# Attention scores: the last 64 channels of both halves of the heads in one set of quarter products, the mixing bias outside the contraction

## The chip, the cores and the metric

The kernel runs on one core of a Trainium2 chip. What counts is the device time of one execution in microseconds (us), as the median of several runs; lower is better.

## The reference, cut to what matters

The layer pools pairs of frames, runs an attention whose score matrices are mixed across heads before and after the softmax, and then a mixture of 16 experts with a shared expert. There are 64 sequences of 62 tokens with 192 channels, 12 heads of 16 channels. The change touches the third and fourth of these lines:

```python
qkv = (x @ w_qkv + b_qkv).reshape(Bq, Nq, 3, H, D).transpose(2, 0, 3, 1, 4)
q, k, v = (qkv[0] * SCALE, qkv[1], qkv[2])
attn = jnp.einsum('bhnd,bhmd->bhnm', q, k)
attn = jnp.einsum('bhnm,hg->bgnm', attn, w_l) + b_l[None, :, None, None]
attn = jax.nn.softmax(attn, axis=-1)
attn = jnp.einsum('bhnm,hg->bgnm', attn, w_w) + b_w[None, :, None, None]
out = jnp.einsum('bhnm,bhmd->bnhd', attn, v).reshape(Bq, Nq, Cq)
return out @ w_proj + b_proj
```

Scores and mixing are one product: for each mixed head g the kernel scales every channel of the keys by w_l of that channel's head and g, and contracts the queries with that over all 192 channels.

## The kernel before, in words

Attention takes two sequences at a time (a tile, 124 tokens); there are 32 tiles. The five engines run the same software pipeline, written out by hand: in step i each engine works on pieces of tiles i-2 to i+3 in the order of its own function `step`, and semaphores tie the engines together. Each engine executes strictly what its `step` lists, so an instruction that waits holds up all that stands behind it there. After the 32 tiles come the shared expert, the routing and the 16 experts, which the change doesn't touch.

In a tile, the scores of the 12 mixed heads lie in two banks of PSUM, `ps_s[0]` for heads 0 to 5 and `ps_s[1]` for 6 to 11 (b=0 and b=1 below). The queries of the two sequences (s=0 and s=1) are the weights, and their results go to partitions 0 to 63 and 64 to 125. `qT` and `ks` hold the first 128 channels at index 0 and the last 64 (`REM`) at index 1. Row 64 of index 1 is a row of ones in `qT` and the bias b_l in `ks`: the bias is a 65th channel of the contraction. `mixed_scores(p, b)` makes the products of one bank: 128 channels and then 65 channels, for each sequence.

The keys are scaled by VectorE (`scaled_keys`, 128 channels, L865) and by GpSimd (`remaining_keys`, 64 channels, L535). From the scores on, a tile goes this way: VectorE takes the negated maximum of each bank (`greatest`, L880). ScalarE exponentiates bank 0 head by head with the maximum as bias (`exponentials_by_head`, L674), and after VectorE has added the maximum to bank 1 (`shifted`, L888), the whole of bank 1 in one instruction (`exponentials_at_once`, L681). Behind this joint exponential stand on ScalarE the copy of `hn2T` (L699), for which TensorE's pooling product with `w_tok_sb` waits, and the copies of keys and queries (`kT`, `qT`) of the next tile. VectorE goes on with the sums (L936), the probabilities (L942) and the next keys.

## Time and profile before

| | us |
|---|---|
| median of 3 runs | 866.22 |
| lowest and highest | 864.69 and 870.28 |
| the profiled execution, its own time | 866.01 |
| span of its trace, first to last instruction | 864.2 |

The trace shows the profiled execution alone; 1.8 us of its time lie outside the span. Times within it count from the span's start. A matmul of 32-bit floats appears as two passes, each with a weight load of its own.

### The profile page before, as it was taken

The page shows a single profiled execution, that of the slowest core. Times are in us where ns is not written, and L with a number is a line of the kernel's source. Part 1 is how long each engine was busy: PE and PEld are TensorE (multiplying, and loading weights), DVE is VectorE, ACT ScalarE, POOL GpSimd, SP SyncE. Part 2 cuts the span into 40 slices and gives each one's busy share as a digit, 9 for nine tenths or more (in the row PEclk, how much of TensorE's full clock was granted, in tenths as well). Part 3 has the DMA queues.
Part 4 walks back from the last instruction along what each step waited for, and adds up shares of the span by engine and source line. Part 5 has one row for each costly group of instructions (what it writes and reads, how often), then busy time and mean ns, then how long its engine had stood idle before and what let it go on. Part 6 is the DMA issues. An engine that isn't in the chain of part 4 may idle for free.

```text
span 864.2 us, 16104 instructions
## 1 busy us (share of the span) xinstructions
PE 830.3 (96%) x4994; PEld 640.1 (74%) x4994; DVE 646.0 (75%) x1377; ACT 414.8 (48%) x1196; POOL 472.5 (55%) x389
## 2 busy tenths in 40 slices
PE   8899999999999999999999979999999999999993
PEld 6566666666666666656565758888888888888883
DVE  4878888888888888827777347778777888888852
ACT  2556666666666666531101235555555555555530
POOL 3656666666666666600000322677776777767754
PEclk9999999999999999999999989999999999999997
DMA  4621111111111111000101165666666666666422
GB/s 100 153 56 46 46 47 46 46 47 46 47 46 46 46 47 28 12 14 22 33 18 36 32 143 122 138 138 138 139 141 146 144 147 145 146 144 144 88 28 22
DMA packets 70671, 68.60 MB, mean 79 GB/s; under 512 B 34318, under 2 KB 58639, under 8 KB 70608
## 3 DMA queue, kind: packets, MB, share of 16 engines
q1 hardware_dynamic: 29442, 54.82, 23.0%
q0 software_dynamic: 40960, 12.99, 10.8%
q8 instruction: 32, 0.52, 0.3%
q14 instruction: 31, 0.25, 0.1%
q10 hardware_dynamic: 206, 0.01, 0.0%
HBM read 55.08 MB, written 12.44 MB: 78 GB/s over the span
## 4 chain that ended last, share of the span: by engine, by line
PE 88%; DVE 3%; DMA 2%; issue 2%; ACT 2%; POOL 1%; SPq 1%; POOLq 0%; DVEq 0%; ACTq 0%
PE bank L1281 59%; PE bank L1611 8%; PE bank L1404 7%; PE bank L1613 4%; PE bank L1412 3%; PE bank L1565 1%; DMA raw_in<-in_w_rem 1%; PE bank L1287 1%; PE bank L1341 1%; ACT oT L732 1%; DMA xp_in<-in_xp 1%; PE bank L1420 1%; PE bank L1553 1%; PE bank L1373 1%; POOL out_h L625 0%
## 5 line engine op out<-in xcount | busy, mean ns | idle before, releaser
L625 POOL DMA_INDIRECT out_h<-base,idx_s x64 | 141.8, 2216 | 78.5 <-DVE base L1211 47.5
L795 ACT ACTIVATE silu<-bank 128x496 f32<-128x496 f32 x96 | 56.1, 585 | 131.1 <-PE bank L1281 130.5
L1219 DVE TENSOR_TENSOR act_sh<-silu,bank 128x496 f32<-128x496 f32 x96 | 64.3, 670 | 61.5 <-PE bank L1281 51.6
L1611 PE MATMUL bank<-w_down,act_hi 128*124 128x384 f32 x360 | 102.9, 356 | 0.0
L1281 PE MATMUL bank<-ks,qT 128*64 128x372 f32 (+3 forms) x512 | 94.4, 488 | 2.0 <-issue 1.8
L535 POOL TENSOR_TENSOR ks<-kT,mix_in 64x1488 f32<-64x1488 f32 x32 | 85.3, 2667 | 16.4 <-ACT kT L705 16.2
L1613 PE MATMUL bank<-w_down,act_lo 128*124 128x192 f32 x360 | 90.3, 251 | 0.0
L606 POOL DMA_INDIRECT xg<-rows_scratch,idx_g x56 | 73.4, 1311 | 29.4 <-issue 26.9
L1281 PE MATMUL bank<-x_hi,w_hi 128*128 128x496 f32 x192 | 76.2, 397 | 1.9 <-DVE act_sh L1219 1.9
L1281 PE MATMUL bank<-x_hi,w_lo 128*128 128x496 f32 x192 | 75.0, 391 | 0.0
L1281 PE MATMUL bank<-x_rem,w_hi 128*128 128x496 f32 x192 | 74.7, 389 | 0.0
L1281 PE MATMUL bank<-x_lo,w_hi 128*128 128x496 f32 x192 | 74.6, 389 | 0.0
L1281 PE MATMUL bank<-x_rem,w_lo 128*128 128x496 f32 x192 | 74.1, 386 | 0.0
L590 POOL DMA_INDIRECT xg<-rows_scratch,idx_all x8 | 10.6, 1326 | 111.0 <-issue 111.0
L802 ACT CAST act_hi<-act_sh 128x496 fp32r<-128x496 f32 x96 | 57.7, 601 | 25.9 <-DVE act_sh L1219 25.9
L1404 PE MATMUL bank<-vs,probT 128*64 128x192 f32 (+1 forms) x768 | 69.4, 330 | 0.0
L370 POOL TENSOR_TENSOR vs<-v_sb,mix_out 128x1152 f32<-128x1152 f32 x32 | 69.4, 2168 | 0.0
L1613 PEld LDWEIGHTS bank<-w_down,act_lo 128*124 128x124 f32 x360 | 67.5, 187 | 0.5
L1226 DVE TENSOR_TENSOR act_lo<-act_sh,act_hi 128x496 fp32r<-128x496 f32 x96 | 64.5, 673 | 4.2 <-ACT act_hi L802 0.9
L1611 PEld LDWEIGHTS bank<-w_down,act_hi 128*124 128x124 f32 x360 | 66.3, 184 | 0.5
L1404 PEld LDWEIGHTS bank<-vs,probT 128*64 128x64 f32 (+1 forms) x768 | 51.1, 136 | 14.3 <-issue 7.2
L1151 DVE TENSOR_TENSOR w_lo<-raw_in,w_hi 128x768 fp32r<-128x768 f32 x64 | 60.6, 951 | 1.3 <-ACT w_hi L770 1.3
(174 smaller groups left out, 1893.0 us busy)
## 6 DMA issues: line engine op xcount, KB each, us to landing
raw_in<-in_w_main SPq DMA_DIRECT2D x16, 768.0 KB, 5.6
raw_in<-in_w_rem SPq DMA_DIRECT2D x32, 384.0 KB, 7.4
raw_down<-in_wd SPq DMA_DIRECT2D x16, 576.0 KB, 4.9
xT_in<-in_xT SPq DMA_DIRECT2D x32, 186.0 KB, 2.5
xp_in<-in_xp SPq DMA_DIRECT2D x32, 186.0 KB
rows_scratch<-row SPq DMA_DIRECT2D x32, 100.8 KB
out_h<-base SPq DMA_DIRECT2D x8, 372.0 KB
out_h<-base,idx_s POOLq DMA_INDIRECT x64, 6.9
```

Source lines behind the costliest of these rows:

```text
L370: return eng.tensor_tensor(vs[p][:, s, 0:PAIRS, :].rearrange("p j (g d) -> p j g d", d=HD), values.rearrange("p (g d) -> p g d", d=HD).uns ...
L535: pool.tensor_tensor(ks[p][0:REM, 1], kT[p][:].unsqueeze(1).to_broadcast([REM, HEADS, TT]), mix_in[0:REM, 1, :].unsqueeze(2).to_broadcast( ...
L606: pool.indirect_dma_start(out=xg[p][:, j, :], out_offset=None, in_=rows_dram, in_offset=bass.IndirectOffsetOnAxis(ap=idx_g[p][:, j:j + 1]. ...
L625: pool.indirect_dma_start(out=out_rows, out_offset=bass.IndirectOffsetOnAxis(ap=idx_s[p][:, j:j + 1].bitcast(U32), axis=0), in_=yo[p][:, j ...
L802: nc.scalar.copy(act_hi[p][:, f, :], act_full[f % 2]).then_inc(act_hi_ready, 1)
L1151: dve.tensor_tensor(w_lo[p][:, m, half, :], raw_in[:, m, half, :], w_hi[p][:, m, half, :].bitcast(F32), ALU.subtract).then_inc(w_lo_ready, 1)
L1219: dve.tensor_tensor(act_full[f % 2], silu[f % 2][:], ps_u[f % 2][:, 0:CAP], ALU.mult).then_inc(act_ready, 1)
L1226: dve.tensor_tensor(act_lo[p][:, f, :], act_full[f % 2], act_hi[p][:, f, :].bitcast(F32), ALU.subtract).then_inc(act_lo_ready, 1)
L1281: ins = nc.tensor.matmul(out, lhsT, rhs, start=(n == 0), stop=(n == len(pairs) - 1))
L1404: ins = nc.tensor.matmul(ps_o[at, :], probT[p][:, j, at], vs[p][:, s, j, :], start=(j == 0), stop=(j == PAIRS - 1))
L1611: nc.tensor.matmul(ps_y[j % 2][0:SLOTS, 0:2 * C], act_hi[p][:, f, slots], w_down[p][:, f].rearrange("p a c -> p (a c)"), start=(f == 0), s ...
L1613: ins = nc.tensor.matmul(ps_y[j % 2][0:SLOTS, C:2 * C], act_lo[p][:, f, slots], w_down[p][:, f, 0, :], start=False, stop=(f == FC_EXP - 1))
```

## The change: what it does

The products over the last 64 channels are made for both banks in one set of four, `other_scores`: bank 0 takes its 64 channels from partitions 0 to 63, bank 1 from partitions 64 to 127, so that with the two sequences each product has 64 rows and 64 (or 62) columns of the array. For this, `kT` and the second part of `qT` are copied twice by ScalarE, and GpSimd's scaled keys are 128 partitions by 6 heads instead of 64 by 12. The first 128 channels are made by `main_scores`, for bank 0 ahead of that set and for bank 1 behind the transposes of `hn`. The bias b_l leaves the contraction. Two small operations for each bank take its place: `below` is the negated maximum of the unbiased scores minus b_l, `exp_bias` is `below` plus b_l. GpSimd makes them for bank 0 at the head of its step (`first_bias`), and ScalarE's exponentials wait for it. VectorE makes them for bank 1, around the normalisation of `row`.

```diff
             def remaining_keys(t, p):
...
-                pool.tensor_tensor(ks[p][0:REM, 1], kT[p][:].unsqueeze(1).to_broadcast([REM, HEADS, TT]),
-                                   mix_in[0:REM, 1, :].unsqueeze(2).to_broadcast([REM, HEADS, TT]),
+                pool.tensor_tensor(ks[p][:, 1, 0:HALF], kT[p][:].unsqueeze(1).to_broadcast([MAIN, HALF, TT]),
+                                   mix_in[:, 1, 0:HALF].unsqueeze(2).to_broadcast([MAIN, HALF, TT]),
                                    ALU.mult).then_inc(ks1_ready, 1)
 
+            def first_bias(t, p):
+
+                if t == 0:
+                    pool.wait_ge(mix_in_loaded, 16 * MIX_LOADS)
+                pool.wait_ge(max_ready, 2 * upto(t, -1) + 1)
+                pool.tensor_tensor(below[0][:], minus_max[p][:, 0:HALF], bl_all[:, 0:HALF],
+                                   ALU.subtract).then_inc(below0_ready, 1)
+                pool.wait_ge(below0_ready, upto(t, 0))
+                pool.tensor_tensor(exp_bias[p][:, 0:HALF], below[0][:], bl_all[:, 0:HALF],
+                                   ALU.add).then_inc(bias0_ready, 1)
+
             def step(i, par):
+                if live(i, 0):
+                    first_bias(i, par)
...
             def exponentials_by_head(t, p):
 
-                act.wait_ge(max_ready, 2 * upto(t, -1) + 1)
+                act.wait_ge(bias0_ready, upto(t, 0))
...
-                    nc.scalar.copy(kT[p][:], ps_qk[REM:MAIN, 2, :]).then_inc(k_ready, 1)
+                    for half in range(2):
+                        ins = nc.scalar.copy(kT[p][half * REM:(half + 1) * REM], ps_qk[REM:MAIN, 2, :])
+                    ins.then_inc(k_ready, 1)
...
-                    nc.scalar.mul(qT[p][0:REM, 1], ps_qk[0:REM, 2, :], float(HD) ** -0.5).then_inc(q_ready, 1)
+                    for half in range(2):
+                        ins = nc.scalar.mul(qT[p][half * REM:(half + 1) * REM, 1], ps_qk[0:REM, 2, :],
+                                            float(HD) ** -0.5)
+                    ins.then_inc(q_ready, 1)
...
-                    dve.wait_ge(mix_in_loaded, 16 * (KC + 1))
-                    dve.tensor_copy(ks[p][REM:REM + 1, 1], bl_row[REM:REM + 1, :].unsqueeze(2)
-                                    .to_broadcast([1, HEADS, TT]))
+                    dve.wait_ge(mix_in_loaded, 16 * MIX_LOADS)
...
-                dve.memset(qT[p][REM:REM + 1, 1], 1.0).then_inc(const_dve, 1)
...
             def shifted(t, p):
 
-                dve.wait_ge(max_ready, 2 * upto(t, 0))
-                dve.tensor_tensor(scores, scores, minus_max[p][:, HALF:HEADS].unsqueeze(2)
+                dve.wait_ge(below1_ready, upto(t, 0))
+                dve.tensor_tensor(exp_bias[p][:, HALF:HEADS], below[1][:], bl_all[:, HALF:HEADS],
+                                  ALU.add).then_inc(bias1_ready, 1)
+                dve.wait_ge(bias1_ready, upto(t, 0))
+                dve.tensor_tensor(scores, scores, exp_bias[p][:, HALF:HEADS].unsqueeze(2)
...
                     greatest(par, 1)
+                    dve.wait_ge(max_ready, 2 * upto(i, 0))
+                    dve.tensor_tensor(below[1][:], minus_max[par][:, HALF:HEADS], bl_all[:, HALF:HEADS],
+                                      ALU.subtract).then_inc(below1_ready, 1)
...
+            def main_scores(p, b):
+
                 for s in range(SEQS):
-                    rows = slice(0, SECOND) if s == 0 else slice(WIN, TT)
-                    keys = slice(s * WIN, (s + 1) * WIN)
-                    at = slice(0, SECOND) if s == 0 else slice(SECOND, SP_)
-                    ins = product(ps_s[b][at, 0:HALF * WIN].rearrange("p (g m) -> p g m", m=WIN), [
-                        (qT[p][:, 0, rows], ks[p][:, 0, g0:g0 + HALF, keys]),
-                        (qT[p][0:REM + 1, 1, rows], ks[p][0:REM + 1, 1, g0:g0 + HALF, keys])])
-                ins.then_inc(s_mm, 1)
+                    rows, keys, at = of_sequence(s)
+                    ins = nc.tensor.matmul(ps_s[b][at, 0:HALF * WIN].rearrange("p (g m) -> p g m", m=WIN),
+                                           qT[p][:, 0, rows], ks[p][:, 0, HALF * b:HALF * (b + 1), keys],
+                                           start=(b == 0), stop=(b == 1))
+                return ins
+
+            def other_scores(p):
+
+                for s in range(SEQS):
+                    rows, keys, at = of_sequence(s)
+                    for b in range(2):
+                        part = slice(b * REM, (b + 1) * REM)
+                        ins = nc.tensor.matmul(ps_s[b][at, 0:HALF * WIN].rearrange("p (g m) -> p g m", m=WIN),
+                                               qT[p][part, 1, rows], ks[p][part, 1, 0:HALF, keys],
+                                               start=(b == 1), stop=(b == 0))
+                return ins
...
-                    pe.wait_ge(ks1_ready, upto(t, 0))
                     count_ge(pe, prob_ready, upto(t, -1))
-                    mixed_scores(p, 0)
+                    main_scores(p, 0)
+                    pe.wait_ge(ks1_ready, upto(t, 0))
+                    other_scores(p).then_inc(s_mm, 1)
...
                 if live(i, 0):
-                    mixed_scores(par, 1)
+                    main_scores(par, 1).then_inc(s_mm, 1)
```

On TensorE a step of the middle of attention began like this before, from the scores to the keys and queries of the next tile; in each pair of rows for one sequence the first product is the 128 channels, the second the 65:

```order
L1281 MATMUL bank_1<-ks,qT 64x372 [waits ks1_ready,prob_ready,ks0_ready,q_ready]
L1281 MATMUL bank_1<-ks,qT 64x372
L1281 MATMUL bank_1<-ks,qT 62x372 x2
L1341 MATMUL bank<-ident,hn 96x124 [waits pool_tanh,hn_ready]
L1341 MATMUL bank<-ident,hn 96x124
L1281 MATMUL bank_1<-ks,qT 64x372 x2
L1281 MATMUL bank_1<-ks,qT 62x372 x2
L1281 MATMUL bank<-hnT,w_qkv_sb 128x124 [waits ks0_ready,k_ready,gate_tanh,q_ready,hnT_ready]
```

The same place on TensorE in the changed kernel (L1334 is `main_scores`, L1345 `other_scores`):

```order
L1334 MATMUL bank_1<-ks,qT 64x372 [waits prob_ready,ks0_ready,q_ready]
L1334 MATMUL bank_1<-ks,qT 62x372
L1345 MATMUL bank_1<-ks,qT 64x372 [waits ks1_ready]
L1345 MATMUL bank_1<-ks,qT 64x372
L1345 MATMUL bank_1<-ks,qT 62x372 x2
L1390 MATMUL bank<-ident,hn 96x124 [waits pool_tanh,hn_ready]
L1390 MATMUL bank<-ident,hn 96x124
L1334 MATMUL bank_1<-ks,qT 64x372
L1334 MATMUL bank_1<-ks,qT 62x372
L1315 MATMUL bank<-hnT,w_qkv_sb 128x124 [waits ks0_ready,k_ready,gate_tanh,q_ready,hnT_ready]
```

All the products over the last channels now stand ahead of the transposes of `hn`, behind a wait of their own, and two instead of four products stand behind the transposes.

On GpSimd the step of a tile in the middle read like this before:

```order
L544 TENSOR_TENSOR rstd_1<-stats,minus_half 124x1 [waits hn2_ready,var2_ready]
L554 TENSOR_TENSOR dT<-xT_in 96x248 [waits xT_loaded0,pool_mm]
L560 TENSOR_TENSOR diff<-xp_in 124x192 [waits pool_seq,xp_loaded0]
L535 TENSOR_TENSOR ks<-kT,mix_in 64x1488 [waits s_mm,k_ready]
L370 TENSOR_TENSOR vs<-v_sb,mix_out 128x1152 [waits o_mm,v_ready]
```

The same step on GpSimd in the changed kernel (L551 and L554 are `first_bias`, L564 is the `rstd` that was L544):

```order
L551 TENSOR_TENSOR below<-minus_max,bl_all 126x6 [waits max_ready]
L554 TENSOR_TENSOR exp_bias<-below,bl_all 126x6 [waits below0_ready]
L564 TENSOR_TENSOR rstd_1<-stats,minus_half 124x1 [waits hn2_ready,var2_ready]
L574 TENSOR_TENSOR dT<-xT_in 96x248 [waits xT_loaded0,pool_mm]
L580 TENSOR_TENSOR diff<-xp_in 124x192 [waits pool_seq,xp_loaded0]
L542 TENSOR_TENSOR ks<-kT,mix_in 128x744 [waits s_mm,k_ready]
L377 TENSOR_TENSOR vs<-v_sb,mix_out 128x1152 [waits o_mm,v_ready]
```

Two small operations, the second waiting for the first, stand at the head of GpSimd's step, ahead of the `rstd` that VectorE's `row` needs.

On VectorE the part of a step from the maximum of bank 1 to the sums read like this before:

```order
L880 TENSOR_REDUCE minus_max<-bank_1 126x6 [waits s_mm]
L853 TENSOR_SCALAR row<-h_all,stats,rstd_1 124x192 [waits rstd2_ready,row_stored1,hn2T_mm]
L888 TENSOR_TENSOR bank_1<-bank_1,minus_max 126x372 [waits max_ready]
L936 TENSOR_REDUCE ssum<-bank_1 126x6 [waits exp_done]
L939 RECIPROCAL ssum<-ssum 126x12 [waits sum_ready]
```

The same part on VectorE in the changed kernel:

```order
L908 TENSOR_REDUCE minus_max<-bank_1 126x6 [waits s_mm]
L957 TENSOR_TENSOR below<-minus_max,bl_all 126x6 [waits max_ready]
L884 TENSOR_SCALAR row<-h_all,stats,rstd_1 124x192 [waits rstd2_ready,row_stored1,hn2T_mm]
L916 TENSOR_TENSOR exp_bias<-below,bl_all 126x6 [waits below1_ready]
L919 TENSOR_TENSOR bank_1<-bank_1,exp_bias 126x372 [waits bias1_ready]
L970 TENSOR_REDUCE ssum<-bank_1 126x6 [waits exp_done]
```

One small operation has come between the maximum and `row`, and one between `row` and the addition to bank 1; each waits for the result of a VectorE operation before it.

## Rows read from the trace of the kernel before

**Rows 1.** The page, part 1: busy time, share of the span, instructions.

```profile
PE 830.3 (96%) x4994; PEld 640.1 (74%) x4994; DVE 646.0 (75%) x1377; ACT 414.8 (48%) x1196; POOL 472.5 (55%) x389
```

**Rows 2.** Chain that ended last, 190 to 230 us: start, us, what.

```profile
207.79 2.32 PE bank L1281 x12
...
218.60 2.33 PE bank L1281 x12
```

**Rows 3.** Timeline of one step, first part: start, us, instruction, [idle before, releaser].

```profile
208.63 1.48 PE L1281 MATMUL bank<-ks,qT 128*64 128x372 f32 x8
...
210.04 0.42 PE L1341 MATMUL bank<-ident,hn 124*96 124x124 f32 x2
210.28 0.53 DVE L880 TENSOR_REDUCE minus_max<-bank 126x6 f32<-126x372 f32 x1
210.39 1.48 PE L1281 MATMUL bank<-ks,qT 128*64 128x372 f32 x8
...
210.72 0.17 DVE L847 BATCH_NORM_AGGREGATE stats<-stats 124x2 f32<-124x6 f32 x1
...
210.90 0.29 ACT L674 ACTIVATE bank<-bank,minus_max 126x62 f32<-126x62 f32 x1
210.93 0.15 DVE L849 TENSOR_SCALAR stats<-stats 124x1 f32<-124x1 f32 x1
...
211.16 0.55 POOL L544 TENSOR_TENSOR rstd<-stats,minus_half 124x1 f32<-124x1 f32 x1 [2.07 <-DVE stats L849]
...
211.93 0.55 DVE L880 TENSOR_REDUCE minus_max<-bank 126x6 f32<-126x372 f32 x1 [0.53 <-PE bank L1281]
...
212.36 0.30 ACT L674 ACTIVATE bank<-bank,minus_max 126x62 f32<-126x62 f32 x1
...
213.26 0.47 ACT L681 ACTIVATE bank<-bank 126x372 f32<-126x372 f32 x1 [0.48 <-DVE bank L888]
...
213.65 0.36 ACT L699 COPY hn2T<-bank 96x248 f32<-96x248 f32 x1
213.75 0.54 DVE L936 TENSOR_REDUCE ssum<-bank 126x6 f32<-126x372 f32 x1 [0.53 <-ACT bank L681]
```

**Rows 4.** Timeline of the same step, second part.

```profile
214.16 0.89 PE L1281 MATMUL bank<-w_tok_sb,dT 96*124 96x192 f32 x4
...
214.49 0.25 ACT L708 ACTIVATE qT<-bank 64x124 f32<-64x124 f32 x1
...
215.44 1.70 DVE L865 TENSOR_TENSOR ks<-bank,mix_in 128x1488 f32<-128x1488 f32 x1
...
219.45 0.54 PE L1281 MATMUL bank<-ks,qT 128*64 128x372 f32 x2
```

**Rows 5.** Instructions of L1281 from 209 to 210 us: ns min/median/max, starts, forms.

```profile
L1281 PE MATMUL bank<-ks,qT x8: 473/476/527, 208.6 to 209.6; 128*64 128x372 f32 x2, 128*62 128x372 f32 x2, 65*64 65x372 f32 x2, 65*62 65x372 f32 x2
```

**Rows 6.** GpSimd's groups by line and shape: count, busy us, mean ns, idle before.

```profile
L554 POOL TENSOR_TENSOR dT<-xT_in 96x248 f32<-96x248 f32 x32 | 22.6, 707 | 9.7 <-DMA xT_in<-in_xT 9.6
L560 POOL TENSOR_TENSOR diff<-xp_in 124x192 f32<-124x192 f32 x32 | 19.0, 595 | 38.4 <-DMA xp_in<-in_xp 38.4
L544 POOL TENSOR_TENSOR rstd<-stats,minus_half 124x1 f32<-124x1 f32 x32 | 17.5, 548 | 74.9 <-DVE stats L849 74.9
...
L519 POOL MEMSET minus_half<- 124x1 f32 x1 | 0.1, 102 | 0.0
```

**Rows 7.** Chain that ended last, 0 to 66 us: start, us, what.

```profile
26.51 0.45 DVE ks L860
26.96 1.69 issue
...
56.43 0.42 PE bank L1341 x2
```

**Rows 8.** Chain that ended last, 330 to 372 us.

```profile
350.86 0.35 PE bank L1341 x2
...
364.65 0.47 DVE bank L888
```

More of the change, by code:

```diff
@@ L49 @@
 CONSTS = 4
+MIX_LOADS = 4
 IN_PIECES, DOWN_PIECES = 4, 2
@@ L159, in audio_tower @@
         mix_in = sb("mix_in", [MAIN, 2, HEADS], scope=att)
[L160 removed]
+        bl_all = sb("bl_all", [SP_, HEADS], scope=att)
         minus_half = sb("minus_half", [TT, 1], scope=att)
@@ L173, in audio_tower @@
         qT = [sb(f"qT{p}", [MAIN, 2, TT], scope=att) for p in range(2)]
-        kT = [sb(f"kT{p}", [REM, TT], scope=att) for p in range(2)]
+        kT = [sb(f"kT{p}", [2 * REM, TT], scope=att) for p in range(2)]
         ks = [sb(f"ks{p}", [MAIN, 2, HEADS, TT], scope=att) for p in range(2)]
@@ L181, in audio_tower @@
         vs = [sb(f"vs{p}", [VR, SEQS, PAIRS, C], scope=att) for p in range(2)]
+        below = [sb(f"below{b}", [SP_, HALF], scope=att) for b in range(2)]
+        exp_bias = [sb(f"exp_bias{p}", [SP_, HEADS], scope=att) for p in range(2)]
         minus_max = [sb(f"minus_max{p}", [SP_, HEADS], scope=att) for p in range(2)]
@@ L278, in audio_tower @@
         max_ready = sem("max_ready")
+        below0_ready = sem("below0_ready")
+        below1_ready = sem("below1_ready")
+        bias0_ready = sem("bias0_ready")
+        bias1_ready = sem("bias1_ready")
         shift_ready = sem("shift_ready")
@@ L651, in _, with spread_mix @@
         def _(act):
-            for k, first, last in ((0, 0, MAIN), (1, MAIN, C)):
-                heads = slice(first // HD, last // HD)
-                act.dma_start(mix_in[0:last - first, k, :], w_l[heads, :].unsqueeze(1)
-                              .to_broadcast([(last - first) // HD, HD, HEADS])).then_inc(mix_in_loaded, 16)
-            act.dma_start(bl_row[REM:REM + 1, :], b_l).then_inc(mix_in_loaded, 16)
+            def spread_mix(rows, k, heads, columns):
+                count = heads.stop - heads.start
+                act.dma_start(mix_in[rows, k, 0:columns.stop - columns.start], w_l[heads, columns].unsqueeze(1)
+                              .to_broadcast([count, HD, columns.stop - columns.start])).then_inc(mix_in_loaded, 16)
+            spread_mix(slice(0, MAIN), 0, slice(0, MAIN // HD), slice(0, HEADS))
+            for half in range(2):
+                spread_mix(slice(half * REM, (half + 1) * REM), 1, slice(MAIN // HD, HEADS),
+                           slice(half * HALF, (half + 1) * HALF))
+            act.dma_start(bl_all[:], b_l.to_broadcast([SP_, HEADS])).then_inc(mix_in_loaded, 16)
             act.wait_ge(const_pool, CONSTS)
-            act.wait_ge(const_dve, 11)
+            act.wait_ge(const_dve, 9)
             nc.scalar.activation(first_tanh[:], minus_half[:], ACT.Tanh)
@@ L669, in exponentials_by_head @@
             def exponentials_by_head(t, p):
-                act.wait_ge(max_ready, 2 * upto(t, -1) + 1)
+                act.wait_ge(bias0_ready, upto(t, 0))
                 for h in range(HALF):
                     scores = ps_s[0][0:SP_, h * WIN:(h + 1) * WIN]
-                    nc.scalar.activation(scores, scores, ACT.Exp, bias=minus_max[p][:, h:h + 1],
+                    nc.scalar.activation(scores, scores, ACT.Exp, bias=exp_bias[p][:, h:h + 1],
                                          accum_out=ssum[p][:, h:h + 1])
@@ L704, in step @@
                     count_ge(act, ks1_ready, upto(t, -2))
-                    nc.scalar.copy(kT[p][:], ps_qk[REM:MAIN, 2, :]).then_inc(k_ready, 1)
+                    for half in range(2):
+                        ins = nc.scalar.copy(kT[p][half * REM:(half + 1) * REM], ps_qk[REM:MAIN, 2, :])
+                    ins.then_inc(k_ready, 1)
                     count_ge(act, s_mm, 2 * upto(t, -2))
                     nc.scalar.mul(qT[p][:, 0], ps_qk[:, 0, :], float(HD) ** -0.5)
-                    nc.scalar.mul(qT[p][0:REM, 1], ps_qk[0:REM, 2, :], float(HD) ** -0.5).then_inc(q_ready, 1)
+                    for half in range(2):
+                        ins = nc.scalar.mul(qT[p][half * REM:(half + 1) * REM, 1], ps_qk[0:REM, 2, :],
+                                            float(HD) ** -0.5)
+                    ins.then_inc(q_ready, 1)
                 if live(i, 1):
@@ L1274, in _ @@
         def _(pe):
-            pe.wait_ge(const_dve, 11)
+            pe.wait_ge(const_dve, 9)
             pe.wait_ge(const_pool, CONSTS)
@@ L1288, in busy, with of_sequence @@
                                      ident[:].unsqueeze(1).to_broadcast([128, 2, 128]), start=True, stop=True)
-            def mixed_scores(p, b):
-                g0 = HALF * b
-                for s in range(SEQS):
-                    rows = slice(0, SECOND) if s == 0 else slice(WIN, TT)
-                    keys = slice(s * WIN, (s + 1) * WIN)
-                    at = slice(0, SECOND) if s == 0 else slice(SECOND, SP_)
-                    ins = product(ps_s[b][at, 0:HALF * WIN].rearrange("p (g m) -> p g m", m=WIN), [
-                        (qT[p][:, 0, rows], ks[p][:, 0, g0:g0 + HALF, keys]),
-                        (qT[p][0:REM + 1, 1, rows], ks[p][0:REM + 1, 1, g0:g0 + HALF, keys])])
-                ins.then_inc(s_mm, 1)
+            def of_sequence(s):
+                rows = slice(0, SECOND) if s == 0 else slice(WIN, TT)
+                at = slice(0, SECOND) if s == 0 else slice(SECOND, SP_)
+                return rows, slice(s * WIN, (s + 1) * WIN), at
+            def main_scores(p, b):
+                for s in range(SEQS):
+                    rows, keys, at = of_sequence(s)
[12 more added lines that the diff above has]
+                return ins
             def shared_in(g, n, b, f, w, banks, done):
```

5 lines of the change are left out of this document (2 added, 3 removed).

## The prediction

> **What bounds the kernel now.** The changed lines run only in attention, so I read the page for the balance of the engines, the chain of waits for what a step of attention costs, and the timeline of one step for what is late in it. The page has TensorE busy in 96% of the span [rows 1], and the chain of the middle of attention runs almost wholly over TensorE, one step every 218.60 - 207.79 = 10.81 us [rows 2]. From this one would say that TensorE's time is the kernel's time, and that whatever is saved there is saved at the end. The timeline shows that it is closer than that. VectorE waits twice in a step, 0.53 us for the second score set and 0.53 us for the joint exponential, and otherwise works or waits for its own results [rows 3]. Behind the joint exponential, at 213.26, comes ScalarE's copy of hn2T at 213.65, and TensorE's pooling product, which waits for that copy, begins at 214.16, 0.15 us after the copy ends (213.65 + 0.36) [rows 3, 4]. TensorE's own work before it is done at nearly the same time. So a second chain is as long as TensorE's: scores, maximum on VectorE, exponentials on ScalarE, copy, pooling product, and from there 219.45 - 214.16 = 5.29 us of TensorE to the next scores [rows 4]. A saving on TensorE counts only as far as this chain gets shorter too, and the change puts new links into it.
>
> **TensorE's part.** A score set is eight passes that last 1.48 us from the first start to the last end [rows 3]; four shapes with two passes each [rows 5]. Two sequences run side by side (eight passes of 0.475 us would be 3.8 us one behind another), so it is four pairs. A pass lasts about 0.475 us and the first 0.05 more [rows 5], so the last pair starts 1.48 - 0.475 = 1.00 after the first; I take 0.36 for the first distance and 0.32 for the two others. A set then holds the array for 1.00 + 0.32 = 1.32 us, and two sets for 2.64. Between the last pass of the first set (208.63 + 1.32 = 209.95) and the transposes at 210.04 lie 0.09 us: the price of turning from half-width products to whole-width ones [rows 3]. After the change there are two main sets of two pairs (0.36 + 0.32 = 0.68 each), one more turn (0.09), and the quarter set: 0.36 + 0.32 if all four quarters run side by side, and some 0.04 to start four. Sum 0.68 + 0.09 + 0.72 + 0.68 = 2.17, a saving of 0.47 us a step on TensorE. No row shows two products in different halves of the rows, so the ends are this and a quarter set of twice the passes, 0.64 us more, which would be 0.17 slower than before. I take the lower end, because halves of the columns do run side by side here [rows 5]. The Trainium skill (TensorEngine Tiling (Array Packing), section Key Properties) has different tiles work in parallel, rows as well as columns; no run here shows it for rows.
>
> **When the maxima can start.** Bank 0 is complete only with the quarter set: 0.68 + 0.09 + 0.36 + 0.04 + 0.475 = 1.64 us after the start, against 1.48 before. VectorE began its maximum at 210.28 although the set ended at 208.63 + 1.48 = 210.11 (at bank 1 it needed 0.06: 210.39 + 1.48 to 211.93), so 0.11 of the 0.16 is covered [rows 3]; 0.05 later remain. Bank 1 is complete some 0.47 earlier, which takes away nearly all of VectorE's wait of 0.53 for it.
>
> **The bias of bank 0.** Before, ScalarE began the first exponential 0.09 us after the maximum (210.28 + 0.53 to 210.90) [rows 3]. Now two GpSimd operations of 6 columns lie between. GpSimd is idle there for 2.07 us [rows 3], so nothing is ahead of them; behind them `rstd` slips, for which VectorE's row waits, but by the sum below it is ready when VectorE gets there. A wait of GpSimd on VectorE costs 0.08 (210.93 + 0.15 to 211.16), a chained one 0.04 as on VectorE (210.72 + 0.17 to 210.93) [rows 3]. With P for one of the operations the first exponential starts 0.08 + P + 0.04 + P + 0.09 = 0.21 + 2P after the maximum, 0.12 + 2P later than before. P has no row. Two operations with two full inputs take 707 ns for 248 columns and 595 ns for 192, which is 2.0 ns a column, and leaves 0.22 us for 6 [rows 6]. The operation of one column takes 0.548, but it is a power; filling one column takes 0.10 [rows 6]. These are the ends; I take 0.25, near the two operations of the same kind and a little up, because the line through them rests on 56 columns. The Trainium skill (GPSIMD Engine Reference, section Elementwise — side-by-side cycle accounting) gives about 2.6 cycles an element, which the 2.0 ns agree with; an estimate from its figure at 1.2 GHz would be P = 0.19 and, by the rule below, a step 0.12 us shorter than with 0.25.
>
> The cover: the six heads follow one another by (212.36 - 210.90) / 5 = 0.29, so the last leaves at 212.65, and the joint exponential began only at 213.26, when VectorE's addition was done [rows 3]. 0.61 us are free. The joint exponential is later by 0.05 + 0.12 + 2P - 0.61 = 2P - 0.44: 0.06 us at P = 0.25, and no change at all at P = 0.22.
>
> **The bias of bank 1.** VectorE gets two operations of about 0.155 each (the smallest it has take 0.15 and 0.17), and two more waits for its own result at 0.04; it mostly starts an operation some 0.08 ahead of the end of the one before, which these two links lose [rows 3]. That is 0.195 twice, 0.39 us a step, against the 0.47 to 0.53 that its wait for bank 1 shrinks. So the addition to bank 1 ends where it did or 0.1 earlier, and the exponentials of bank 0 are the later of the two. It also sets a floor: with P near zero, VectorE's round is 10.81 - 0.53 + 0.39 = 10.67, because the 0.53 behind the addition (the joint exponential itself) stays.
>
> **Edits at nothing.** ScalarE's second copies of kT and of the last queries, at most 0.25 us each, come ahead of the keys' start: the queries were there at 214.49 + 0.25 = 214.74, VectorE came to the keys at 215.44, so 0.70 us cover 0.50 [rows 4]. If they didn't, the keys would wait for the rest. GpSimd's keys have half the columns and end earlier; TensorE was not waiting for them. One more small load at the start is needed only at the first keys.
>
> **The ends of attention.** Two operations for the ones in qT are left out ahead of TensorE's first work: 0.4 less, an estimate from VectorE's smallest operations (0.15) with a gap each [rows 3]. The copy of the bias row for the second tile stood in the chain with 0.45 + 1.69 = 2.14: 2.0 less, with nought as the other end, since a transfer follows in this stretch that may not come sooner [rows 7]. In the last tile nothing overlaps, and the chain goes through VectorE's addition [rows 8]: 0.4 more. Together -2.0.
>
> **The sum.** Between the transposes at 56.43 and those at 350.86 lie 294.4 / 10.81 = 27 steps [rows 7, 8]. 27 x 0.06 = 1.6, less 2.0: 866.0 - 0.4 = **865.6 us**, made on the profiled execution (866.01), which lies 0.2 from the median. The ends of P: at the floor 27 x (-0.14) - 2.0 = -5.8, so 860.2; at 0.548 27 x 0.66 - 2.0 = 15.8, so 881.8. Without the 2.0 at the ends, each is that much higher.
>
> **The rivals.**
> 1. *The saving on TensorE shows in full*, because the chain over the maxima has more slack than I read: 27 x (-0.47) - 2.0 = -14.7, so 851.3. For it speaks the chain of waits, which hardly leaves TensorE [rows 2]; against it VectorE's floor of 10.67.
> 2. *GpSimd's detour is dear* (slower): the first exponential waits for two operations, and from P = 0.22 up each 0.1 us of P costs 27 x 0.2 = 5.4 us; beyond P = 0.42 the kernel is over 1% slower, up to 881.8. The power operation speaks for it, the fit against [rows 6].
> 3. *The quarters don't run four at a time* (slower): the set lasts 0.64 longer, the maximum of bank 0 comes that much later with nothing left to cover it: 27 x 0.70 - 2.0 = 16.9, so 882.9. No row speaks against it.
> 4. *Products start strictly in the written order*: each pass would then wait for the one before it in its quarter, and the last of the quarter set start 0.96 later: 27 x 1.02 - 2.0 = 25.5, so 891.5. Before, the order was sequence 0 with 128 and 65 channels and then sequence 1, and a set took 1.48 us, which four pairs fill [rows 3, 5]; in strict order sequence 1 could only begin with the last passes of sequence 0. The Trainium skill (TensorE: Matmul & The Clock Gate, section The mechanism) states this strict order; the trace disagrees with it for halves of the columns.
>
> **Chances.** The two chains level as summed (862 to 870) 0.53; at or near the floor (860 to 862) 0.15; rival 1 0.08; rival 2 (870 to 882) 0.12; rival 3 0.10; rival 4 0.02. The range 858 to 882 leaves out rivals 1, 4 and most of 3, just under 0.2. What a measurement of this kernel can tell from no change is about 1%, 857.6 to 874.9. Faster by more: rival 1 and a little of the floor, 0.10. Slower: rivals 3 and 4 and over half of 2, 0.20. Within: 0.70.
>
> **What the profile after would show.** Right: score passes in a step 2.2 us in all, a GpSimd operation of 126x6 at 0.2 to 0.3 us, the first exponential some 0.6 us after the maximum, the joint exponential directly behind the sixth head with no wait for VectorE, TensorE waiting some 0.5 us a step ahead of the pooling product, and a step of 10.7 to 11.0 us. Wrong: quarter passes that start 0.3 us apart (rival 3), GpSimd at 0.5 us (rival 2), or TensorE still without a wait and a step of 10.3 us (rival 1).

## The result and the profile after

The changed kernel takes 872.35 us (median of 7 runs, 870.0 to 874.91) against 866.95 for the kernel before (7 runs, 863.85 to 870.28). The ratio is 1.0064, with a 95% interval of 1.0042 to 1.0086: 0.6% slower, 5.4 us, where 0.05% faster was forecast. The time lies inside the range of 858 to 882. The profiled execution of the changed kernel took 872.35 us with a span of 870.3.

The page of the changed kernel, part 1 (busy time, share of the span, instructions), to be held against [rows 1], and the first line of part 4, the share of each engine in the chain that ended last:

```profile
PE 820.5 (94%) x4994; PEld 624.3 (72%) x4994; DVE 664.5 (76%) x1437; ACT 434.3 (50%) x1260; POOL 445.5 (51%) x453
...
PE 72%; DVE 11%; issue 6%; ACT 4%; DMA 3%; POOL 1%; SPq 1%; POOLq 0%; DVEq 0%; ACTq 0%
```

TensorE has 9.8 us less to do, and the time rose. In the middle of attention the chain of waits shows what took its place (start, us, what), here from one `row` to the next:

```profile
212.75 0.37 DVE row L884
...
213.22 0.57 DVE bank L919
...
214.19 0.38 ACT hn2T L725
...
214.70 0.89 PE bank L1315 x4
...
220.06 0.77 PE bank L1334 x4
220.84 0.83 PE bank L1345 x8
...
221.69 0.10 DVE minus_max L908
...
222.83 0.52 DVE minus_max L908
...
223.92 0.37 DVE row L884
```

Before, this chain was almost wholly TensorE's [rows 2]. Now it leaves TensorE at the end of the scores, runs through VectorE's two maxima, `row` and the addition to bank 1 (L919), and comes back over the copy of hn2T to the pooling product (L1315). In the step before, from the `row` at 201.42 to the one at 212.75, it stays on VectorE for the whole round but for one exponential. Of the two chains of the prediction the second has become the longer one. From one `row` to the next it is 223.92 - 212.75 = 11.17 us, against 10.81 for a step before. The median of all steps in the middle of attention is 11.17, too.

The timeline of one step (start, us, instruction, idle before and its releaser) answers to [rows 3]:

```profile
219.99 0.84 PE L1334 MATMUL bank<-ks,qT 128*64 128x372 f32 x4
...
220.77 0.85 PE L1345 MATMUL bank<-ks,qT 64*64 64x372 f32 x8
...
221.55 0.42 PE L1390 MATMUL bank<-ident,hn 124*96 124x124 f32 x2
221.69 0.55 DVE L908 TENSOR_REDUCE minus_max<-bank 126x6 f32<-126x372 f32 x1
...
221.90 0.84 PE L1334 MATMUL bank<-ks,qT 128*64 128x372 f32 x4
...
222.32 0.20 POOL L551 TENSOR_TENSOR below<-minus_max,bl_all 126x6 f32<-126x6 f32 x1 [2.05 <-DVE minus_max L908]
...
222.60 0.20 POOL L554 TENSOR_TENSOR exp_bias<-below,bl_all 126x6 f32<-126x6 f32 x1
...
222.67 1.60 PE L1315 MATMUL bank<-hnT,w_qkv_sb 97*128 97x124 f32 x12
222.75 0.55 POOL L564 TENSOR_TENSOR rstd<-stats,minus_half 124x1 f32<-124x1 f32 x1
222.79 0.55 DVE L908 TENSOR_REDUCE minus_max<-bank 126x6 f32<-126x372 f32 x1
222.89 0.29 ACT L700 ACTIVATE bank<-bank,exp_bias 126x62 f32<-126x62 f32 x1 [0.52 <-POOL exp_bias L554]
...
223.27 0.71 POOL L574 TENSOR_TENSOR dT<-xT_in 96x248 f32<-96x248 f32 x1
223.37 0.63 DVE L957 TENSOR_TENSOR below<-minus_max,bl_all 126x6 f32<-126x6 f32 x1
...
224.21 0.16 DVE L916 TENSOR_TENSOR exp_bias<-below,bl_all 126x6 f32<-126x6 f32 x1
...
224.34 0.30 ACT L700 ACTIVATE bank<-bank,exp_bias 126x62 f32<-126x62 f32 x1
...
224.40 0.55 DVE L919 TENSOR_TENSOR bank<-bank,exp_bias 126x372 f32<-126x372 f32 x1
...
224.99 0.47 ACT L707 ACTIVATE bank<-bank 126x372 f32<-126x372 f32 x1 [0.23 <-DVE bank L919]
...
225.87 0.89 PE L1315 MATMUL bank<-w_tok_sb,dT 96*124 96x192 f32 x4 [0.45 <-ACT hn2T L725]
```

Nearly everything is where the prediction put it, and one line is not: VectorE's `below` (L957), an operation on six columns, lasts 0.63 us where 0.155 was forecast. It begins 0.10 after GpSimd's `dT` (223.27; the difference of two frames, for a later tile) and ends at 224.00, 0.02 after `dT` does (223.27 + 0.71 = 223.98). Its twin on VectorE, `exp_bias` (L916), starts when GpSimd is idle and takes 0.16. All executions of `below` in the middle of attention (ns min/median/max, first and last start, shapes):

```profile
L957 DVE TENSOR_TENSOR below<-minus_max,bl_all x21: 166/627/682, 66.7 to 290.4; 126x6 f32<-126x6 f32 x21
```

The smallest, 166 ns, belongs to the two of these tiles in which `dT` began after `below`; there it met the operations behind `below` instead. In the kernel before `dT` had the same length [rows 6], but ran in another place. Its timeline in the step of [rows 3]:

```profile
211.68 0.71 POOL L554 TENSOR_TENSOR dT<-xT_in 96x248 f32<-96x248 f32 x1
...
212.39 0.37 DVE L853 TENSOR_SCALAR row<-h_all,stats,rstd 124x192 f32<-124x192 f32 x1
```

There VectorE's only operation beside `dT` was a maximum that reads PSUM, and `row` began as `dT` ended. In five steps between 100 and 300 us it was otherwise: `dT` came late, in three of them for want of its input, and `row` ran beside it. In the longest of these meetings `row` took 0.70 us instead of 0.37 and ended 0.11 after `dT`:

```profile
146.99 0.71 POOL L554 TENSOR_TENSOR dT<-xT_in 96x248 f32<-96x248 f32 x1 [0.54 <-DMA xT_in<-in_xT]
147.11 0.70 DVE L853 TENSOR_SCALAR row<-h_all,stats,rstd 124x192 f32<-124x192 f32 x1
```

That step took 11.13 us instead of 10.82. So the trace of the kernel before already held the collision that the change then brought into nearly every step.

In the changed kernel the maximum of bank 1 starts 222.79 - 219.99 = 2.80 us after the first scores, 0.50 earlier than the 211.93 - 208.63 = 3.30 of before [rows 3], and `below` follows it. `dT` starts 223.27 - 219.99 = 3.28 after them instead of 211.68 - 208.63 = 3.05, mostly since two GpSimd operations now stand ahead of `rstd` and `dT` (without them, in experiment 3, it is 3.12). So `dT` has just begun when the new VectorE operation comes.

### The profile page after: what moved, and what is told of

Same layout as the page of the kernel before. It is cut to its first block, busy times and chain, and to the rows that moved or that the text cites. A ratio compares the mean times of both kernels' runs of the same rounds, so it can differ in the third digit from the quotient of the medians.

```text
span 870.3 us, 16263 instructions
## 1 busy us (share of the span) xinstructions
PE 820.5 (94%) x4994; PEld 624.3 (72%) x4994; DVE 664.5 (76%) x1437; ACT 434.3 (50%) x1260; POOL 445.5 (51%) x453
## 4 chain that ended last, share of the span: by engine, by line
PE 72%; DVE 11%; issue 6%; ACT 4%; DMA 3%; POOL 1%; SPq 1%; POOLq 0%; DVEq 0%; ACTq 0%
PE bank L1315 42%; PE bank L1660 8%; PE bank L1453 6%; PE bank L1662 4%; PE bank L1345 3%; PE bank L1461 2%; PE bank L1334 2%; DVE minus_max L908 2%; DVE bank L919 2%; DMA xp_in<-in_xp 2%; DMA raw_in<-in_w_rem 1%; PE bank L1614 1%; DVE row L884 1%; ACT oT L763 1%; ACT hn2T L725 1%
## 5 line engine op out<-in xcount | busy, mean ns | idle before, releaser
L1315 PE MATMUL bank<-x_hi,w_hi 128*128 128x496 f32 x192 | 76.3, 398 | 5.9 <-DVE act_sh L1253 5.7
L1315 PE MATMUL bank<-x_hi,w_lo 128*128 128x496 f32 x192 | 75.0, 391 | 0.0
L1315 PE MATMUL bank<-x_rem,w_hi 128*128 128x496 f32 x192 | 74.7, 389 | 0.0
L1315 PE MATMUL bank<-x_lo,w_hi 128*128 128x496 f32 x192 | 74.6, 389 | 0.0
L1315 PE MATMUL bank<-x_rem,w_lo 128*128 128x496 f32 x192 | 74.3, 387 | 0.0
L700 ACT ACTIVATE bank<-bank,exp_bias 126x62 f32<-126x62 f32 x192 | 55.1, 289 | 19.2 <-POOL exp_bias L554 19.1
L542 POOL TENSOR_TENSOR ks<-kT,mix_in 128x744 f32<-128x744 f32 x32 | 45.7, 1429 | 30.3 <-ACT kT L732 30.3
```

The source lines that it names most:

```text
L1315: ins = nc.tensor.matmul(out, lhsT, rhs, start=(n == 0), stop=(n == len(pairs) - 1))
```

## The experiments

The theory after this reading, called the port theory: a VectorE operation that reads two operands from SBUF (where the tiles lie, apart from the scores in PSUM), or that goes from SBUF to SBUF as `row` does, cannot run while GpSimd works on SBUF, and what the change lost is this collision. Two rivals: the two GpSimd operations delay the exponentials by more than the 0.61 us of cover (detour theory), and VectorE's two new operations with their waits are simply too long (link theory). The kernel before took 865.61 us beside experiments 1 to 4, 866.32 beside 5 to 8 and 864.97 beside 9; "step" is the median from one tile's first scores to the next's in the middle of attention, 10.82 in the kernel before and 11.17 in the changed one.

**1. Both pairs out.** The bias of both banks is the negated maximum alone; `b_l` is left out of the scores.

```
-                if live(i, 0):
-                    first_bias(i, par)
...
-                dve.tensor_tensor(exp_bias[p][:, HALF:HEADS], below[1][:], bl_all[:, HALF:HEADS],
-                                  ALU.add).then_inc(bias1_ready, 1)
...
-                    dve.tensor_tensor(below[1][:], minus_max[par][:, HALF:HEADS], bl_all[:, HALF:HEADS],
-                                      ALU.subtract).then_inc(below1_ready, 1)
...
```

> Leaves out b_l altogether (a constant over the keys, which the softmax takes out again): neither pair of small operations, the negated maximum itself is the bias. Port theory (VectorE's subtraction for bank 1 cannot run beside a GpSimd operation: 0.17 us alone, 0.63 beside dT): the links go, TensorE's saving of 0.47 us shows, a step of 10.35 us against 10.82 before and 11.17 after, 27 x -0.47 = -12.7, and -4 in the first four steps as in the changed kernel: about 850 us. Rival, that the quarter products themselves cost (a later maximum of bank 0): a step of 10.8 and 862 us.

Measured 857.09 us, ratio 0.9886 (0.9845 to 0.9926), a step of 10.62. Faster, but the step misses the expected 10.35 by 0.27. The reason is in its chain of waits, 190 to 222 us:

```profile
204.03 0.65 DVE row L881
...
214.75 0.66 DVE row L881
```

`row` takes 0.65 to 0.66 here and 0.37 in the changed kernel: without VectorE's pair `row` comes earlier and meets `dT`. The collision has moved, not gone. Experiment 5 tests this.

**2. VectorE's pair out, GpSimd's left.** The bias of bank 1 is the negated maximum, that of bank 0 is computed as in the changed kernel; nothing else changes against it.

```
-                dve.tensor_tensor(exp_bias[p][:, HALF:HEADS], below[1][:], bl_all[:, HALF:HEADS],
-                                  ALU.add).then_inc(bias1_ready, 1)
...
-                    dve.tensor_tensor(below[1][:], minus_max[par][:, HALF:HEADS], bl_all[:, HALF:HEADS],
-                                      ALU.subtract).then_inc(below1_ready, 1)
...
```

> VectorE's pair for bank 1 is left out (the maximum itself is added), GpSimd's pair for bank 0 stays. Port theory: the addition comes some 0.8 us earlier and the joint exponential waits only for the sixth head, 0.35 us earlier than after the change: a step of 10.8 us, 863 us. Detour theory (the wait of the exponentials for GpSimd costs the time): a step stays at 11.17 us, 872 us.

Measured 863.92 us, ratio 0.9988 (0.9963 to 1.0013), a step of 10.84. The whole loss is gone with GpSimd's detour still in place, so the detour theory falls as the cause of it. The collision isn't gone here either: `row` meets `dT` and takes 0.64 us (mean). But from 200 to 225 us the chain of waits doesn't go through `row`; it goes over GpSimd's pair (0.20 and 0.21) and the six heads.

**3. GpSimd's pair out, VectorE's left.**

```
-                if live(i, 0):
-                    first_bias(i, par)
...
-                act.wait_ge(bias0_ready, upto(t, 0))
+                act.wait_ge(max_ready, 2 * upto(t, -1) + 1)
```

> GpSimd's pair for bank 0 is left out (the maximum itself is the bias of the exponentials), VectorE's pair stays. Port theory: GpSimd's rstd and dT come 0.2 to 0.45 us earlier, so VectorE's subtraction still waits for the end of dT and ends only some 0.15 us earlier: a step of 11.0 us, 868 us. Detour theory: the step falls to 10.8 us or less, 862 us.

Measured 865.59 us, ratio 1.001 (0.9985 to 1.0035), a step of 11.01. `dT` starts 3.12 us after the first scores (median) instead of 3.28, and `below`, which then meets less of it, takes 470 ns (median) instead of 627. Less of a collision, and a step between those of the changed kernel and of experiment 2.

**4. dT moved behind the bias.** Everything of the change stays; GpSimd's `dT` waits until VectorE's pair is done.

```
                 if live(i, 3):
...
+                    if live(i, 0):
+                        pool.wait_ge(bias1_ready, upto(i, 0))
                     pool.wait_ge(xT_loaded[p], loaded_of(t, p))
```

> All the arithmetic of the changed kernel; GpSimd begins dT only after VectorE's second small operation for bank 1. Port theory: the subtraction takes 0.17 us in every step instead of 0.63, the addition comes 0.46 us earlier, the joint exponential waits for the sixth head: a step of 10.8 us, 863 us. Link theory (two more chained operations cost VectorE their time whatever runs beside them) and detour theory: a step stays at 11.17 us, 872 us.

Measured 862.9 us, ratio 0.9964 (0.9943 to 0.9985), a step of 10.85. VectorE's groups by line and shape from 100 to 300 us (count, busy us, mean ns, idle before):

```profile
L886 DVE TENSOR_SCALAR row<-h_all,stats,rstd 124x192 f32<-124x192 f32 x18 | 6.8, 379 | 0.0
...
L959 DVE TENSOR_TENSOR below<-minus_max,bl_all 126x6 f32<-126x6 f32 x18 | 3.0, 167 | 0.6
L918 DVE TENSOR_TENSOR exp_bias<-below,bl_all 126x6 f32<-126x6 f32 x18 | 2.8, 157 | 0.0
```

The same two VectorE operations with the same waits take 0.167 and 0.157 us, and the step is 0.32 shorter. The link theory falls. Against the changed kernel that is 27 x 0.32 = 8.6 us, and the two ratios differ by 0.0100, 8.7 us of 866. The chain of waits now goes where the prediction had it, over GpSimd's pair and the six heads, directly into the joint exponential (L709):

```profile
206.46 0.20 POOL below L551
...
206.74 0.21 POOL exp_bias L554
...
207.03 1.87 ACT bank L702 x12
208.90 0.37 ACT bank L709
```

**5. Both pairs out, dT behind row.** Experiment 1, also without `b_l` in the scores, with the `dT` of GpSimd's step held until VectorE has done `row`.

```
+                    if live(i, -2):
+                        pool.wait_ge(hn2_ready, upto(i - 2, 0))
                     pool.wait_ge(xT_loaded[p], loaded_of(t, p))
```

> As e1 (b_l left out), and GpSimd begins dT only after VectorE's row. Port theory: in e1 it was row that ran beside dT, in 0.66 us instead of 0.37; without that the addition comes 0.28 us earlier and the step falls from 10.62 to 10.35 us, 25 x 0.27 = 7 less: 850 us. Rival, that 10.62 is VectorE's or TensorE's own round: row is shorter, the step stays at 10.62 and the time at 857 us.

Measured 846.95 us against 866.32, ratio 0.9798 (0.9769 to 0.9826), a step of 10.34: the fastest version here. `row` is back at 0.38:

```profile
L883 DVE TENSOR_SCALAR row<-h_all,stats,rstd 124x192 f32<-124x192 f32 x19 | 7.2, 379 | 0.0
```

In its chain of waits of 200 to 225 us TensorE has nearly every piece again, with score passes (L1327 the 128 channels, L1338 the quarters) of 0.78 a set:

```profile
207.39 0.78 PE bank L1327 x4
208.16 0.78 PE bank L1338 x8
...
209.30 0.78 PE bank L1327 x4
```

The step is 10.82 - 10.34 = 0.48 shorter than before, which is TensorE's saving as summed (0.47). In the changed kernel it is hidden behind the chain over the maxima.

**6. One term of the ends alone.** The kernel before, with the copies of the bias row moved ahead of the loop.

```
-                    dve.tensor_copy(ks[p][REM:REM + 1, 1], bl_row[REM:REM + 1, :].unsqueeze(2)
-                                    .to_broadcast([1, HEADS, TT]))
...
+            dve.wait_ge(mix_in_loaded, 16 * (KC + 1))
+            for p in range(2):
+                dve.tensor_copy(ks[p][REM:REM + 1, 1], bl_row[REM:REM + 1, :].unsqueeze(2)
+                                .to_broadcast([1, HEADS, TT]))
```

> The kernel before, with both copies of the bias row moved ahead of the first tile, where VectorE waits anyway. If the 4.3 us that the changed kernel gains in the first four steps come from that copy: first four steps 44.7 to 45 us instead of 49.0 and 861 us. If only its own 2.1 us: 46.9 and 863.5 us. If the transfer behind it takes the gain: 49 and 865.6 us. Steps in the middle unchanged at 10.82.

Measured 863.47 us against 866.32, ratio 0.9974 (0.995 to 0.9998): by the ratio 2.3 us (0.2 to 4.3), for the copy that the prediction put at 2.0. The first scores come 1.47 later, since the copy now waits ahead of all for its load, which the chain shows:

```profile
2.59 5.95 DMA bl_row<-in_b_l
```

But the first four steps take 45.50 us instead of 48.96, and the last scores start at 357.20 instead of 359.43. Not all of the 3.46 is the copy's. In the profile of the kernel before, after TensorE had waited 1.27 us for `hn`, its granted clock stood at 0.50, the lower of its two levels, 1.2 instead of 2.4 GHz, for 3.4 us of the fourth step. The line shows this stretch of the kernel before, its length, the busy time of each engine, and the granted clock third from the end; no other profile here has this at that place:

```profile
58.50:61.90 3.40, 3.40 (x17) 3.39 (x16) 2.80 (x6) 2.06 (x11) 1.22 (x2) 0.50 0.03 9
```

The 12 passes over `hnT` took 2.71 us there and 1.60 in experiment 6, and the fourth step 13.67 against 12.62: of the gain, up to 1.05 us is this stretch.

**7. dT twice.** The changed kernel with the same `dT` written twice, one behind the other.

```
+                    pool.tensor_tensor(dT[p][:], xT_in[p][:, :, 0, :], xT_in[p][:, :, 1, :],
+                                       ALU.subtract).then_inc(dT_first, 1)
+                    pool.wait_ge(dT_first, upto(t, 0))
```

> The changed kernel with GpSimd making dT twice (the same result, 0.71 us more behind it, off every other path). Port theory: VectorE's small subtraction or the operation right behind it waits for the second as well, some 0.5 to 0.7 us more a step: 11.7 to 11.9 us, 885 to 891 us. Any theory in which dT is only a neighbour: a step stays at 11.17 us and 872 us.

Measured 893.95 us, ratio 1.0303 (1.0259 to 1.0347), a median step of 11.68. Both small VectorE operations now wait, each for one of the two (groups of 100 to 300 us):

```profile
L920 DVE TENSOR_TENSOR exp_bias<-below,bl_all 126x6 f32<-126x6 f32 x17 | 14.1, 832 | 0.0
L961 DVE TENSOR_TENSOR below<-minus_max,bl_all 126x6 f32<-126x6 f32 x17 | 10.7, 631 | 0.6
```

GpSimd's work alone, with nothing added on VectorE, took `exp_bias` from 0.16 to 0.83 us (mean; median 0.67). Two operations delay the step by 0.5 more than one did. The time is 3 us above the expected range. Seven steps of 12.2 to 14.0 us, together 9.1 us longer than as many of the median, more than account for it. In each of them the GpSimd operation that follows, `diff`, came right behind the second `dT`, and `exp_bias` waited for both:

```profile
209.22 0.80 POOL L578 TENSOR_TENSOR dT<-xT_in 96x248 f32<-96x248 f32 x1
209.38 1.22 DVE L920 TENSOR_TENSOR exp_bias<-below,bl_all 126x6 f32<-126x6 f32 x1
...
209.99 0.59 POOL L584 TENSOR_TENSOR diff<-xp_in 124x192 f32<-124x192 f32 x1
```

In three of the seven, those of 13.9 to 14.0, TensorE's granted clock also fell: in one of them, after a wait of 1.51 us for hn2T, it stood at 0.50 from 224.8 to 228.2.

**8. The maximum in PSUM.** The changed kernel with bank 1's negated maximum and `below` kept in unused columns of that bank of PSUM, so that VectorE's pair has one operand in SBUF instead of two.

```
+                out = minus_max[p][:, 0:HALF] if b == 0 else ps_s[1][0:SP_, 400:400 + HALF]
...
-                dve.tensor_tensor(exp_bias[p][:, HALF:HEADS], below[1][:], bl_all[:, HALF:HEADS],
+                dve.tensor_tensor(exp_bias[p][:, HALF:HEADS], ps_s[1][0:SP_, 408:408 + HALF], bl_all[:, HALF:HEADS],
...
```

> The changed kernel with bank 1's maximum and below kept in free columns of that bank of PSUM, so that VectorE's two small operations have one input in SBUF instead of two; number and order of instructions unchanged. Port theory, with two inputs in SBUF as the condition: below takes 0.17 us beside dT, but row, which then comes before dT ends, is stretched as in e1, so the step gains only 0.2: 11.0 us, 868 us. If any operation of VectorE waits for GpSimd whatever its inputs: below stays at 0.63 and the step at 11.17 us, 872 us.

Measured 867.58 us, ratio 1.0022 (0.9998 to 1.0046), a step of 10.97. The pair is free of GpSimd, though `dT` has not moved (3.27 us after the first scores, `below` 3.39), and now `row`, which comes next, meets `dT` (groups of 100 to 300 us):

```profile
L884 DVE TENSOR_SCALAR row<-h_all,stats,rstd 124x192 f32<-124x192 f32 x18 | 11.2, 621 | 0.0
...
L958 DVE TENSOR_TENSOR bank<-bank,bl_all 126x6 f32<-126x6 f32 x18 | 3.1, 172 | 0.6
L917 DVE TENSOR_TENSOR exp_bias<-bank,bl_all 126x6 f32<-126x6 f32 x18 | 2.7, 150 | 0.0
```

So what counts for the pair is where its operands lie, not that both engines are busy.

**9. One half of the rows instead of four quarters.** Experiment 5 with the products of both banks over the last channels in the same 64 rows, and GpSimd's keys as in the kernel before.

```
...
-                        part = slice(b * REM, (b + 1) * REM)
+                        part = slice(0, REM)
...
-                                               qT[p][part, 1, rows], ks[p][part, 1, 0:HALF, keys],
+                                               qT[p][part, 1, rows], ks[p][part, 1, HALF * b:HALF * (b + 1), keys],
```

> As e5 (b_l left out, dT behind row), but the products over the last 64 channels of both banks take their rows from partitions 0 to 63, so that the two banks share a half of the array's rows; GpSimd's keys are 64 partitions by 12 heads again. If the halves of the rows run side by side in e5 and TensorE's round is what bounds it: two more pairs of passes, 0.64 us, a step of 10.95 to 11.0 us and 846.95 + 27 x 0.63 = 864 us. If the quarters gave nothing and the shorter step came from elsewhere: 10.34 and 847 us.

Measured 867.91 us against 864.97, ratio 1.003 (1.0002 to 1.0057), a step of 10.95; the time is some 4 us over what I expected, the step fits. Of these, 1.8 lie in the first four steps (45.56 us instead of 43.77); the rest is open. In the chain of waits from 200 to 225 us the set, 0.78 in experiment 5, takes

```profile
206.80 1.40 PE bank L1336 x8
```

The step grows by 10.95 - 10.34 = 0.61. That is the price named for the case that the quarters don't run side by side (0.64). GpSimd's longer keys (2.67 us instead of 1.43) are not in that chain, which is TensorE's but for a copy of 0.37, so it is the quarters that TensorE's saving comes from.

## Why the prediction was wrong

**The step that failed** is the term of the bias of bank 1: "VectorE gets two operations of about 0.155 each ... 0.39 us a step", and with it the conclusion that "the exponentials of bank 0 are the later of the two". The second operation measured 0.16, the first 0.63, because it waited for the end of GpSimd's `dT`. That term is 0.48 larger, and with it the floor that the prediction gave for VectorE's round becomes 10.67 + 0.48 = 11.15, against a measured step of 11.17. The joint exponential, which waits for VectorE's addition, started 213.26 - 208.63 = 4.63 after the first scores [rows 3]; now it starts 224.99 - 219.99 = 5.00 after them, 0.37 later instead of 0.06. The sixth head ends at 224.34 + 0.30 = 224.64, 4.65 after the scores: on that side the sum held. Experiment 4 takes away the collision alone, and the step is 10.85, where the sum had 10.81 + 0.06 = 10.87. That the time lies inside the stated range is luck: 870 to 882 was the band of rival 2, a dear GpSimd operation, which is not what happened.

What I had left out is that GpSimd is more to VectorE than a supplier. The `row` of 0.70 us in the trace of the kernel before would have shown it. I filled VectorE's wait with new operations and asked only when their inputs are ready, not what GpSimd does at that time: `dT`, which was harmless beside a wait and a maximum. Of what the new GpSimd operations push back I followed `rstd` alone, and `dT` behind it was pushed as well, so that it covers `below` in full (experiment 3: 0.47 where it isn't pushed). The Trainium skill (GPSIMD Engine Reference, section Key points) says that GpSimd "Shares its SBUF interfaces with VectorE — contention with DVE instructions in a 2-port perf mode or with two SBUF inputs". The trace agrees, 0.167 us alone and 0.627 beside `dT`; I had not weighed that rule. Another page of the Trainium skill (SBUF — State Buffer, section SBUF: two separate sides) has whichever of the two begins first hold what they share for its whole instruction: `below` begins 0.10 after `dT` and ends 0.02 after it, which agrees too.

**The sum mended.** From the first scores of the fifth step on, attention takes 363.89 - 18.68 - 44.69 = 300.5 us to its last scores, against 359.43 - 18.40 - 48.96 = 292.1 before: 8.4 more over 27 steps, a mean of 0.31 instead of 0.35, since for the last tiles there is no `dT` left to collide with: the last two steps take 10.85 and 10.08 us, against 10.82 and 10.05 before. The start of attention gave back 4.27 - 0.28 = 4.0 in its first four steps, up to 1.05 of it the clock stretch of experiment 6, and from the last scores to the end of the program it is 506.44 - 504.74 = 1.7 more. 8.4 - 4.0 + 1.7 = 6.1 is the difference of the two spans, near the 5.4 of the medians. The last of these is no finding: the part behind the last scores, in which the kernels differ in the last tile alone, took 503.4 to 510.3 us in the profiles of this study. It goes with TensorE's granted clock, whose mean from 470 to 550 us was 1.00 in the profile of 503.4 (experiment 2) and 0.91 in the one of 510.3 (experiment 8). It was 0.96 in both kernels compared here, so their 1.7 stays open.

**The other terms.**
- *TensorE's part* was right. The first set leads the quarter set by 220.77 - 219.99 = 0.78, the quarter set the transposes by 0.78, the second main set the next product by 0.77, 2.33 in all. Before, a set led what followed it by 210.04 - 208.63 = 1.41 [rows 3], twice 2.82. The difference is 0.49, against 0.47 summed. The 0.04 booked for starting four quarters rested on no row, and no run shows it: the quarter set leads by no more than a main set. Experiment 5 shows the saving in the step. TensorE waits 0.45 us ahead of the pooling product, as foreseen.
- *The maximum of bank 0* starts 221.69 - 219.99 = 1.70 after the scores, 1.65 before: the 0.05 of the sum.
- *The bias of bank 0*: one GpSimd operation takes 0.20, near the break-even of 0.22 that I named and below the 0.25 that I took. The first exponential starts 222.89 - 222.24 = 0.65 after the maximum, against 0.21 + 2 x 0.25 = 0.71. Rival 2 is out.
- *The ends of attention* had -2.4 at the start, where 4.0 came. Experiment 6 gives 2.3 us (0.2 to 4.3) for the copy of the bias row, booked at 2.0; in its profile it had gained 3.46 - 1.47 = 2.0 up to the end of the first four steps, up to 1.05 of it the clock stretch. So the 2.0 of the copy is neither shown nor refuted. The changed kernel gained 4.0 up to there, with the same stretch in it; what the remainder is, the runs don't tell.
- *Rival 1* (851.3) did not come about: TensorE saved what it says, but the chain over the maxima has no slack as long as a bias pair is in it. *Rival 3* (882.9) had its price right, 0.61 against 0.64, in a kernel made for it; here the quarters run side by side. *Rival 4* is out too: TensorE's set of eight quarter passes lasts 0.85.

**The bias itself** costs more than the prediction's 0.06 lets one think, which counts from the kernel before. Experiments 4 and 5 differ by 10.85 - 10.34 = 0.51 a step: the pairs eat all of TensorE's saving even without the collision. GpSimd's pair is enough for that: with it alone (experiment 2) the step is 10.84. `b_l` is one number for a head and the same for all keys, so the softmax over the keys takes it out again. A version that leaves it out and keeps `dT` clear of `row` (experiment 5) is 2.0% faster than the kernel before (1.7 to 2.3).

## What to carry to other kernels

When a change puts operations on GpSimd or VectorE, lay the timelines of the two beside each other: list the VectorE operations with both operands in SBUF, or like `row` a `tensor_scalar` from SBUF to SBUF, and the GpSimd operations that will run at that time, and price each meeting with what is left of the GpSimd operation, not with the VectorE operation's own length. A small operation put ahead on an engine moves all that is queued behind it; follow each of those to its new neighbours, too. Look in the trace before for an operation that now and then lasts twice as long: it can show which meetings cost time. And where a collision costs time, the cure can be one wait on the engine that has slack: here 0.32 us a step for a line that delays a `dT` nobody waits for yet.

## What the runs showed of the hardware

- A VectorE `tensor_tensor` on 126x6 with both operands in SBUF takes 0.167 us alone and 0.627 (up to 0.682) beside a GpSimd `tensor_tensor` of 0.71, ending 0.02 after it. With one operand in PSUM it takes 0.172 beside the same work (experiment 8). The maximum that reads PSUM took 0.55 beside `dT` before [rows 3], and 0.55 mostly beside `rstd` now.
- A `tensor_scalar` of 124x192 from SBUF to SBUF has one full operand and is held up as well: 0.38 alone, 0.66 beside `dT` (experiments 5 and 1). Not every operation from SBUF to SBUF is: in the changed kernel a `tensor_reduce` of 96x248 took 0.41 us with `dT` beginning inside it (22.70), against 0.40 at 222.43, and in the kernel before a `batch_norm_stats2` of 124x192 took its 0.36 in the midst of a GpSimd `tensor_tensor` of 2.15 (217.95).
- A GpSimd `tensor_tensor` on 126x6 takes 0.20 us, less than the 0.55 of the one-column power operation [rows 6].
- Products in four quarters of the array run side by side: eight passes of the quarter set last 0.85 us, the four passes over 128 channels 0.84; with both banks in one half of the rows the set holds the chain for 1.40, against 0.78.
- With the granted clock at 0.50 TensorE's 12 passes over `hnT` took 2.71 us, with 1.00 they took 1.60 (experiment 6).
